# Edge counts from summed one-hots, and slice sums divided where they are read

### Which function is being tuned?

```python
deg = jnp.maximum(jax.ops.segment_sum(jnp.ones(dst.shape), dst, num_segments=6250), 1.0)
deg_isqrt = deg ** (-0.5)
xn = _layernorm(x)                                   # x is 6250 x 256
# first layer: sums over 100000 edges (sorted by dst), counts and weighted counts
agg = segment_sum(edge_weight[:, None] * xn[src], dst)
...
# last layer: slice tokens, divided by the slices' summed weights
slice_norm = slice_weights.sum(axis=2)
slice_token = jnp.einsum('bhnc,bhng->bhgc', fx_mid, slice_weights)
slice_token = slice_token / (slice_norm[..., None] + 1e-05)
q, k, v = slice_token @ W_q, slice_token @ W_k, slice_token @ W_v
```

### What was edited?

Instead of counting each of a group's eight one-hot tiles by a product of its own, VectorE halves the group's one-hots three times by additions (8 tiles to 4, to 2, to 1), and one product counts the sum. The first addition waits until the products of the group two before are done. In stage_heads the slice sums are divided by the summed weights (plus 1e-5) as they are read from PSUM, with the slices on the partitions; the broadcast of the summed weights by a product, and the addition, reciprocal and division on [64, 512] behind the projection are gone, and so the bias is weighted by the weights' sum divided by itself plus 1e-5.

```diff
+        many = [st.sb(f"many{r}", [P, GT // 2, P], BF16) for r in range(2)] if count else None
...
         def main_dve(dve):
+            def fold(n):
+                to, h = many[n % 2], GT // 2
+                wait(dve, multiplied, n - 1)
+                dve.tensor_tensor(to[:], eq[n % ONEHOTS][:, 0:h, :], eq[n % ONEHOTS][:, h:GT, :], ALU.add).then_inc(folded, 1)
+                wait(dve, folded, 2 * n + 1)
+                dve.tensor_tensor(to[:, 0:h // 2, :], to[:, 0:h // 2, :], to[:, h // 2:h, :], ALU.add).then_inc(folded, 1)
+                wait(dve, folded, 2 * n + 2)
+                dve.tensor_tensor(to[:, 0, :], to[:, 0, :], to[:, 1, :], ALU.add).then_inc(summed, 1)
+
             def prepare(n):
...
                 wait(dve, eq_done, n + 1)
+                if count:
+                    fold(n)
                 dve.tensor_tensor(m[r][:], eq[r][:], k.ew_f[:, e].rearrange("p (u a) -> p u a", a=1).to_broadcast([P, GT, P]), ALU.mult).then_inc(m_done, 1)
...
                 ins = pe.matmul(b[:, 0:GW], m[o][:, u, :], g[r][:, u, :], start=(u == 0), stop=(u == GT - 1 and not count))
-                if count:
-                    ins = pe.matmul(b[:, GW:SW], eq[o][:, u, :], k.ones_b[:, 0:1], start=False, stop=(u == GT - 1))
+                if count and u == GT - 1:
+                    wait(pe, summed, n + 1)
+                    ins = pe.matmul(b[:, GW:SW], many[n % 2][:, 0, :], k.ones_b[:, 0:1], start=False, stop=True)
...
+                dve.tensor_copy(Tt[:, :, D], k.bank[5][:, 0:NC4]).then_inc(divided, 1)
+                dve.tensor_scalar(rn[:], k.bank[5][:, 0:NC4], 1e-5, None, ALU.add).then_inc(divided, 1)
+                dve.wait_ge(divided, 2)
+                dve.reciprocal(rn[:], rn[:]).then_inc(divided, 1)
+                dve.wait_ge(divided, 3)
+                dve.tensor_tensor(Tt[:, :, D], Tt[:, :, D], rn[:], ALU.mult)
                 for c in range(NC4):
-                    dve.tensor_copy(Tt[:, c, 0:D], k.bank[3 + c // 2][:, c % 2 * D:(c % 2 + 1) * D])
-                dve.tensor_copy(Tt[:, :, D], k.bank[5][:, 0:NC4]).then_inc(t_read, 1)
+                    ins = dve.tensor_scalar(Tt[:, c, 0:D], k.bank[3 + c // 2][:, c % 2 * D:(c % 2 + 1) * D], rn[:, c:c + 1], None, ALU.mult)
+                ins.then_inc(t_read, 1)
...
-                pe.matmul(b[1][0:SLICES, :], k.ones[0:1, 0:SLICES], norm[:], start=True, stop=True)
...
-                dve.tensor_scalar(rn[:], by_head(b[1]), 1e-5, None, ALU.add).then_inc(max_done, 1)
-                dve.wait_ge(max_done, 1)
-                dve.reciprocal(rn[:], rn[:]).then_inc(max_done, 1)
-                dve.wait_ge(max_done, 2)
-                dve.tensor_tensor(tokT[:], by_head(b[0]), rn[:], ALU.mult).then_inc(tok_done, 1)
+                dve.tensor_copy(tokT[:], by_head(b[0])).then_inc(tok_done, 1)
```

More of the change, by code:

```diff
@@ L1198, in stage_aggregate @@
         gathered = [[st.pool_dma(f"gathered{r}_{h}") for h in range(2)] for r in range(RING)]
-        eq_done, m_done, multiplied, copied, window_turned, acc_added, ones_set = (
-            st.sem(n) for n in ("eq_done", "m_done", "multiplied", "copied", "window_turned", "acc_added", "ones_set"))
+        eq_done, m_done, multiplied, copied, window_turned, acc_added, ones_set, summed, folded = (
+            st.sem(n) for n in ("eq_done", "m_done", "multiplied", "copied", "window_turned", "acc_added", "ones_set", "summed", "folded"))
         blank, cleared, row_loaded, dup_done, idx_done, weighted, row_done, scattered, at_loaded, at_turned = (
@@ L2247, in stage_heads @@
         norm = st.sb("norm", [1, HS])
+        rn = st.sb("rn", [P, NC4])
+        divided = st.sem("divided")
         t_read, t_turned, t_out = st.sem("t_read"), st.sem("t_turned"), st.sem("t_out")
@@ L2269, in stage_heads @@
         wide = [SLICES, HEADS, SDIM]
-        tokT, qT, kT, vv, at, atT, oT, rn = (st.sb(n, wide) for n in "tokT qT kT vv at atT oT rn".split())
+        tokT, qT, kT, vv, at, atT, oT = (st.sb(n, wide) for n in "tokT qT kT vv at atT oT".split())
         odd = st.sb("odd", [SLICES, HEADS // 2, D])
@@ L2328, in _ @@
                 dve.tensor_reduce(peak[:], by_head(b[5]), AX.X, ALU.max).then_inc(max_done, 1)
-                dve.wait_ge(max_done, 3)
+                dve.wait_ge(max_done, 1)
                 dve.tensor_tensor(at[:], by_head(b[5]), each(peak), ALU.subtract).then_inc(sub_done, 1)
```

### What did one profiled run look like?

How to read it: one execution, slowest core, us unless ns; L and a number is a source line. 1 busy time by engine, 2 the same in 40 slices (tenths; PEclk the granted TensorE clock), 3 DMA queues, 4 the chain that set the end, 5 groups by cost and what they waited for, 6 DMA issues and landing times. The chain is left out here.

```text
span 4178.0 us, 41741 instructions
## 1 busy us (share of the span) xinstructions
PE 2928.2 (70%) x13016; PEld 2216.1 (53%) x13016; DVE 1827.8 (44%) x3387; ACT 781.5 (19%) x1777; POOL 2616.7 (63%) x2695
## 2 busy tenths in 40 slices
PE   2867777777768745696776766666577777777768
PEld 2755555555544633584655544444355555555547
DVE  3644444444444730273333333332255555555533
ACT  0411111111113311231111111000022222222220
POOL 1277777777760331256777777777577777777701
PEclk9988888888888556998888888888699999999969
DMA  1334444444432433683444433333344444444405
GB/s 61 99 115 119 120 120 119 120 119 119 118 104 90 138 104 115 193 278 105 119 119 116 120 106 110 106 109 110 92 121 126 126 126 126 127 127 125 124 26 187
DMA packets 280442, 501.67 MB, mean 120 GB/s; under 512 B 61259, under 2 KB 180689, under 8 KB 280074
## 3 DMA queue, kind: packets, MB, share of 16 engines
q0 software_dynamic: 126528, 346.64, 28.9%
q1 hardware_dynamic: 139852, 139.57, 10.7%
q10 hardware_dynamic: 13824, 12.59, 0.9%
HBM read 412.72 MB, written 85.58 MB: 119 GB/s over the span
## 5 line engine op out<-in xcount | busy, mean ns | idle before, releaser
L1293 PE MATMUL bank<-g,m 128*128 128x256 f32 (+1 forms) x4704 | 1568.4, 461 | 923.9 <-DMA g<-d_t,src_i 590.7
L1222 POOL DMA_INDIRECT g<-d_t,src_i x1568 | 1572.5, 1003 | 521.1 <-issue 520.8
L1293 PEld LDWEIGHTS bank<-g,m 128*128 128x128 f32 x4704 | 924.2, 224 | 1253.1 <-issue 574.3
L1222 POOL DMA_INDIRECT g<-d_xn,src_i x784 | 791.9, 1010 | 255.1 <-issue 255.1
L1244 DVE TENSOR_TENSOR eq<-iota,rel_f 128x1024 bf16<-128x1024 f32 x294 | 357.7, 1217 | 457.4 <-PE bank L1293 400.7
L1257 DVE TENSOR_TENSOR accT<-bank,accT 128x256 f32 x294 | 122.7, 417 | 573.2 <-PE bank L1281 572.9
L1247 DVE TENSOR_TENSOR m<-eq,ew_f 128x1024 f32<-128x1024 bf16 x294 | 360.1, 1225 | 10.1
L1228 ACT ACTIVATE s<-bank 128x256 f32<-128x256 f32 (+1 forms) x294 | 111.6, 380 | 1005.6 <-PE bank L1293 551.8
L1997 POOL DMA_DIRECT2D xt<-d_xs x80 | 43.0, 538 | 168.9 <-issue 166.7
L1163 PE MATMUL bank<-wg,side_lg 128*128 128x256 f32 (+1 forms) x392 | 142.7, 457 | 2.9 <-DVE side_lg L1155 2.9
L1295 PE MATMUL bank<-ones_b,eq 128*128 128x1 bf16 x784 | 139.6, 178 | 0.0
(11 more groups left out here) (386 smaller groups left out, 4401.5 us busy)
## 6 DMA issues: line engine op xcount, KB each, us to landing
g<-d_t,src_i POOLq DMA_INDIRECT x1568, 2.8
g<-d_xn,src_i POOLq DMA_INDIRECT x784, 2.8
side_xn<-d_xn SPq DMA_DIRECT2D x96, 128.0 KB, 2.5
d_x<-x SPq DMA_DIRECT2D x48, 256.0 KB, 3.6
d_swT<-wkv SPq DMA_DIRECT2D x48, 256.0 KB, 3.7
swT<-d_swT SPq DMA_DIRECT2D x24, 512.0 KB, 3.4
xt<-d_xs POOLq DMA_DIRECT2D x80, 128.0 KB, 2.6
d_ys<-y ACTq DMA_DIRECT2D x80, 128.0 KB, 2.3
```

The source lines that it names most:

```text
L1222: pool.indirect_dma_start(g[n % RING][:, u, 0:D], None, table, bass.IndirectOffsetOnAxis(ap=k.src_i[:, t:t + 1], axis=0)).then_inc(gathere ...
L1293: ins = pe.matmul(b[:, 0:GW], m[o][:, u, :], g[r][:, u, :], start=(u == 0), stop=(u == GT - 1 and not count))
```

### What were the times without the change?

| | |
|---|---|
| time, median of 3 runs | 4184.23 us (4180.55 to 4201.93) |
| profiled execution: time, span | 4179.45 us, 4178.0 us |
| granted TensorE clock, mean | 0.858 |
| busy: PE, PEld, DVE, ACT, POOL | 2928.2, 2216.1, 1827.8, 781.5, 2616.7 us |
| gathers of the first aggregation (d_xn) | from 207.5 to 1237.0 us |
| counting products (bank<-ones_b,eq) on PE | 784, 139.6 us |
| eq and m on DVE, all three aggregations | 294 each, 357.7 and 360.1 us |

### What happened to the run time?

Change in run time: +0.61%.

The changed kernel took 4215.82 us (median of 10 runs, 4198.94 to 4235.51) against 4185.65 us before (10 runs). The ratio is 1.0061, 95% interval 1.0042 to 1.0080: about 26 us slower by the ratio, 30 us by the medians. The profiled execution took 4221.11 us (span 4219.6 us, granted clock 0.847); the one before, 4179.45 us.

What follows compares the result with a forecast made beforehand. The prediction took GpSimd's gathers to pace the first aggregation, lengthened by VectorE operations with two SBUF inputs. It summed 4184 + 70 (gathers) - 5 (heads) to about 4249 us and predicted 4245 us, range 4195 to 4295.

Steps and rivals of the forecast that it cites:

- GpSimd paces the stage: First aggregation: 784 gathers at 1010 ns plus gaps of about 0.3 us set the pace; no gap waits for a product.
- removing seven of eight counting products buys almost nothing: First aggregation: taking out some 120 us of TensorE products gains almost nothing, since TensorE waits for gathers there.
- the size of the hits: Gathers lengthened by VectorE in the first aggregation: 1.2 us per group instead of 0.5, near 70 us on 98 groups.
- The heads: stage_heads: losing the broadcast product and a 3.35 us reciprocal for four small operations saves about 5 us.

### Why the direction was right and the size was not

**The main cause.** The change made the kernel slower because it parts two VectorE operations that stood back to back in each group of 8 gathers: the comparison eq, which makes the one-hots, and m, their product with the edge weights. GpSimd's gathers pace the first aggregation, and a gather that starts under a VectorE operation with two SBUF inputs lasts until 0.82 us after that operation's end. Back to back, eq lengthened a gather in 77 of 98 groups and m none; parted by a new wait for the group two before, eq lengthens one in 49 groups and m one of its own in 72. The gathers' mean rose from 1010 to 1054 ns, 34.6 us on 784 gathers. Of their excess over an undisturbed gather's 947 ns, m's share rose from 0 to 42.2 us and eq's fell from 42.7 to 35.0 us. With one counting product per group, the wait, and none of the additions (most counts missing), the kernel took 4211 us, as long as with the whole change; with the wait taken out as well, 4158.6 us. The kernel before took 4190.3 us beside them. So the wait costs some 52 us, and what the removed products and the division in another place give back (0.7% of the time where the wait is left out) hides a part of it.

The page "SBUF — State Buffer" of the Trainium skill, section "Who interferes with whom", says that a VectorE instruction with two SBUF inputs contends with a GpSimd instruction that reads SBUF, because its second input comes through an interface the two share. The traces agree, in that a gather under eq took 1.56 us and one under a reciprocal with a single input 0.94 us, and the gather reads its row numbers from SBUF. No run here isolates the interface itself.

**That GpSimd paces the stage: right.** The idle time between its gathers stayed at 255 to 257 us in every run. The gathers' excess was 50 us before, 85 us changed, and 145 us with the additions put between eq and m without a wait; its change, with the 5.3 us of the heads (the stage that divides the slice sums), falls within the measured interval of the changed kernel and of each of the four other runs. The granted TensorE clock differed too (0.858 before, 0.847 changed, 0.834 in the slowest order), but the gathers waited 0.6 us at most for products in any run. A slower clock can act on them only through the times at which VectorE's operations start; no run isolates that.

**That removing seven of eight counting products buys almost nothing: right for TensorE's own time within some 10 us, wrong for the kernel.** Without wait and additions the removal, together with the 5.3 us of the heads, made the kernel 0.7% faster than before. The 24 us beside the heads are in the gathers: a group's products end earlier, eq starts earlier, and a gather that meets it waits 0.26 us instead of 0.55 us. That products move the gathers by way of VectorE's starting time was not in the sum. What the removal gives with the wait in place is not shown: every run had it.

**The step that failed: the size of the hits.** The prediction gave eq 0.5, the additions 0.15 to 0.3 and m 0.5 us per group, 1.2 us together against 0.5 us before, and so 70 us more. It put the whole of the 0.5 us down to eq, carried it over to m, and gave the additions a hit of their own, each apart from the others. Before, eq had 0.44 us and the side (the dense work beside the aggregation) 0.06 us of it. With the change, the excess per group was 0.36 for eq, 0.02 for the additions and 0.43 us for m, with the side's 0.05 us some 0.87 us in all: 35 us more, half of the forecast. Two things were missed:

- The additions take 0.43, 0.29 and 0.23 us, less together than the 1.25 us from one gather to the next, and they mostly begin just behind a gather's start. Only 17 of 294 lengthened one. m, which follows them, takes the hit.
- The starts are not independent. Where the side's last step (0.43 us, two inputs) ran just ahead of eq and had delayed a gather itself (40 of the 49 times that eq went unhit), eq began just after the start of one gather, ended about when the next one started, and cost nothing; so eq was hit in 49 groups of 98, where it had been 77.

**The heads: right.** About 5 us were forecast, 5.3 us measured. The forecast time of 4245 us was 29 us too high; the gathers' 35 us in place of 70 us explain it.

**What was not seen at all.** The cost hangs on the order, and the additions need not cost anything. With a third buffer for the sums, which makes the wait needless, and the additions behind m, the whole computation took 4157.5 us, 0.8% faster than before (ratio 0.9923, 0.9895 to 0.9950); the same operations and buffers with the additions between eq and m took 4273 us. After a gather lengthened by eq, the next one starts about when m ends if m follows eq at once, and just after m has begun if the 0.96 us of additions stand between: m was hit in none of the 98 groups in the first order and in all 98 in the second.

What stays open is why the gathers of the two later aggregations differ from execution to execution (mean 1003 to 1009 ns in the six traces, without a change there): starts that fall otherwise against the gathers would do it, but no run isolates that.

### What carries over to other kernels?

Where GpSimd's indirect gathers pace a stage, look at what VectorE runs when each begins, and not only at how busy either engine is: lay out operations with two SBUF inputs so that, after one has lengthened a gather, the next gathers start where one operation of the row ends and another begins. Back to back is not enough: eq and m in a row cost one long gather, eq, additions and m in a row two. Compare a row's starts and ends with the 1.25 us from one gather to the next: m in the wrong place cost 0.9 us a group, in the right place nothing. A change that shifts such operations needs its hits counted in the trace, since hits added up one by one were a factor of two off here.

### What did the runs show of the hardware?

- A gather (an indirect DMA issue of GpSimd) is sensitive only near its start: it took 0.95 us with VectorE idle, and, when it began under an operation with two SBUF inputs, ended 0.82 us after that operation, up to 2.00 us in all. An addition that began 0.06 us after a gather did nothing to it (0.95 us; additions behind m, 867.80 and 867.86). Nor does every gather that begins under such an operation wait: in the first aggregation of the six traces, 948 of 1034 that began with over 0.17 us of it left were lengthened, and the other 86 had all begun within 0.045 us of its start.
- VectorE operations with one SBUF input or with one of two inputs in PSUM did not lengthen it: 0.945 us on average for 73 gathers that began under the reciprocal, 0.946 us for 26 under the addition of a PSUM bank to the accumulator (kernel before).
- The order of the same VectorE operations moved the kernel by 116 us of 4190.
